# An adapter and expert-MLP kernel on one core: operand splits and loads moved around the boundary between two pairs

### What is the reference?

```python
# adapter, per batch, weights by language id
h = relu(x @ A1[lang] + a1[lang])                     # 512 -> 128
y = x + h @ A2[lang] + a2[lang]                       # 128 -> 512
x = x + layernorm(y) * gamma[lang] + beta[lang]
# MLP, per batch; the last 128 output columns by expert id
h = gelu(x @ W1 + b1)                                 # 512 -> 2048, exact gelu
x = x + concat([h @ W2 + b2, h @ We[e] + be[e]], -1)  # 2048 -> 384 and 128
```

### Which lines change?

For pairs after the first: at the end of step 7 VectorE writes the low parts of B21 where it formed half of T3, and both halves of T3 now come at the head of step 0 of the next pair; ScalarE writes B21's high parts ahead of T2's. ScalarE's queue issues the next pair's first w1 load after the casts of B11 in step 7, where it had stood ahead of the step's first sum. SyncE loads B12 in step 6 instead of step 7. At the end of the first pair VectorE does T1, B11's low parts and the rest of w1's low parts ahead of g's, T2 comes after the C21 sum, and ScalarE does B21's and T2's high parts in the next step. In every pair the second load of the second batch's transposed x (step 2) is issued ahead of w2's.

```diff
--- before.py
+++ after.py
@@ -777,6 +777,12 @@
         act_expert_hi(eng, 1, 0)
         act_expert_hi(eng, 1, 1)
 
+    def act_next_blocks(eng, m):
+        for c in range(2):
+            act_block_hi(eng, m, B21, c)
+        for c in range(2):
+            act_t_hi(eng, m, T2, c)
+
     def act_step(eng, i, m, k):
         if i is first and k == 0:
             return
@@ -789,11 +795,11 @@
             act_g(eng, before(i), GROUPS - 1, C21)
         if i is not first and k < GROUPS - 1:
             load_w1(eng, i, k + 1)
-        if m and k == GROUPS - 1 and i is not first:
-            load_w1(eng, m, 0)
         act_first_sum(eng, i, k)
         if i is first and k % 2 == 1:
             act_w2_hi(eng, k - 1)
+        if k == 0 and before(i) is first:
+            act_next_blocks(eng, i)
         if k == 0 and i is not first:
             for c in range(2):
                 act_t_hi(eng, i, T3, c)
@@ -815,6 +821,7 @@
             if k == GROUPS - 1 and i is not first:
                 for c in range(2):
                     act_block_hi(eng, m, B11, c)
+                load_w1(eng, m, 0)
         act_g(eng, i, k, C11)
         if i is first:
             act_w1_hi(eng, k + 1)
@@ -833,11 +840,8 @@
         act_g(eng, i, k, C22)
         if i is first and k in (3, 5):
             act_w2_hi(eng, k)
-        if m and k == GROUPS - 1:
-            for c in range(2):
-                act_t_hi(eng, m, T2, c)
-            for c in range(2):
-                act_block_hi(eng, m, B21, c)
+        if m and k == GROUPS - 1 and i is not first:
+            act_next_blocks(eng, m)
 
 
 
@@ -1128,6 +1132,12 @@
             dve_sum_u2(eng, i, k)
         dve_sum_c12(eng, i, k)
         dve_sum_c22(eng, i, k)
+        if k == GROUPS - 1:
+            for c in range(2):
+                dve_t1(eng, m, c)
+            for c in range(2):
+                dve_b_lo(eng, m, B11, c)
+            dve_rest_w1_lo(eng)
         dve_g_lo(eng, i, k, C11)
         dve_finishes(eng, m, k)
         if k in ADAPTER_DOWN:
@@ -1158,23 +1168,20 @@
             if k == 4:
                 dve_turns(eng, m, 0, 0)
             return
-        for c in range(2):
-            dve_t1(eng, m, c)
-        for c in range(2):
-            dve_b_lo(eng, m, B11, c)
-        dve_rest_w1_lo(eng)
         dve_w2_lo(eng, k)
+        dve_sum_c21(eng, i, k)
         for c in range(2):
             dve_t2(eng, m, c)
-        dve_sum_c21(eng, i, k)
-        dve_t3(eng, m, 0)
 
     def dve_next_blocks(eng, i):
 
-        dve_t3(eng, i, 1)
-        for of in (B21, B22):
-            for c in range(2):
-                dve_b_lo(eng, i, of, c)
+        for c in range(2):
+            dve_t3(eng, i, c)
+        if before(i) is first:
+            for c in range(2):
+                dve_b_lo(eng, i, B21, c)
+        for c in range(2):
+            dve_b_lo(eng, i, B22, c)
         dve_t4(eng, i, 0)
 
     def dve_step(eng, i, m, k):
@@ -1264,7 +1271,8 @@
             for c in range(2):
                 dve_t2(eng, m, c)
             dve_sum_c21(eng, i, k)
-            dve_t3(eng, m, 0)
+            for c in range(2):
+                dve_b_lo(eng, m, B21, c)
         if not m and last:
             dve_g_lo(eng, i, k, C12)
             dve_g_lo(eng, i, k, C22)
@@ -1710,8 +1718,11 @@
             if i is not first and k == 0:
                 load_xT_pair(eng, m, 0, 0)
                 store(eng, before(i), 0)
+            if m and k == 2:
+                load_xT_pair(eng, m, 1, 2)
             if m and i is not first and k == 6:
                 keep_turned(eng, m, 1, 1)
+                load_blocks(eng, m, B12)
             if k % 2 == 0 and (i is not first or k > 0):
                 if i is first:
                     load_w2_raw(eng, k)
@@ -1721,7 +1732,8 @@
             if i is first and k == 6:
                 keep_turned(eng, m, 1, 1)
             if m and k == GROUPS - 1:
-                load_blocks(eng, m, B12)
+                if i is first:
+                    load_blocks(eng, m, B12)
                 load_blocks(eng, m, B11)
                 load_blocks(eng, m, B22)
                 load_blocks(eng, m, B21)
@@ -1737,8 +1749,6 @@
             if m and k == 1:
                 load_xT_pair(eng, m, 1, 0)
                 load_aw(eng, m, 1, 0, language_b)
-            if m and k == 2:
-                load_xT_pair(eng, m, 1, 2)
             if after and k == GROUPS - 1:
                 load_aw(eng, after, 0, 0, next_language)
         if i is first:
```

### Where does the old version spend its time?

The page is one execution under the profiler, slowest core; times in us unless marked ns, Lnnn a source line. Parts: engine busy times, 40 slices in busy tenths (PEclk is TensorE's granted clock), DMA queues, the critical chain, the costliest instruction groups (busy, mean ns, idle before and its releaser), DMA issues.

```text
span 1441.5 us, 18907 instructions
## 1 busy us (share of the span) xinstructions
PE 1421.8 (99%) x6220; PEld 1164.3 (81%) x6220; DVE 1024.5 (71%) x1645; ACT 522.0 (36%) x842; POOL 689.3 (48%) x644
## 2 busy tenths in 40 slices
PE   9999989999999999999999999999999989999999
PEld 6878878888888887888878888888887878888887
DVE  6999886786866858667686776867767577664434
ACT  4733444232533225332243333432244222432231
POOL 5987466352473425834167342663436634261102
PEclk9999999999999999999999999999999999999999
DMA  7856897456855668466673667735778447654332
GB/s 227 291 169 200 224 327 281 172 170 194 270 206 190 186 196 258 182 222 167 212 274 137 223 179 230 274 139 205 204 203 293 152 154 208 186 216 161 132 110 88
DMA packets 273957, 292.39 MB, mean 203 GB/s; under 512 B 129602, under 2 KB 230722, under 8 KB 265796
## 3 DMA queue, kind: packets, MB, share of 16 engines
q1 hardware_dynamic: 264068, 188.15, 43.6%
q10 hardware_dynamic: 9792, 103.03, 18.9%
HBM read 238.70 MB, written 52.43 MB: 202 GB/s over the span
## 4 chain that ended last, share of the span: by engine, by line
PE 76%; DVE 8%; DMA 5%; issue 4%; POOL 3%; SPq 2%; ACT 1%; DVEq 0%; POOLq 0%; ACTq 0%
PE down L276 13%; PE down L275 13%; PE down L277 13%; PE up_b L275 4%; PE up_b L276 4%; PE up_b L277 4%; DMA bo_raw<-x_turned 4%; PE up_c L275 3%; PE up_c L276 3%; PE up_c L277 3%; PE up_a L276 3%; PE up_a L275 3%; PE up_a L277 3%; DVE bo L1002 2%; DMA xTs_raw<-xT 2%
## 5 line engine op out<-in xcount | busy, mean ns | idle before, releaser
L275 PE MATMUL down<-w,g 128*128 128x512 f32 x1024 | 399.3, 390 | 2.5 <-DVE g L877 2.3
L277 PE MATMUL down<-w,g 128*128 128x512 f32 x1024 | 399.1, 390 | 0.0
L276 PE MATMUL down<-w,g 128*128 128x512 f32 x1024 | 399.0, 390 | 0.0
L1349 POOL TENSOR_TENSOR w<-w_raw,ones 128x256 fp32r<-128x256 f32 x125 | 92.5, 740 | 509.0 <-DMA w_raw<-m_we 508.9
L877 DVE TENSOR_TENSOR g<-g_raw,g 128x512 fp32r<-128x512 f32 x256 | 233.5, 933 | 88.6 <-ACT g L660 88.6
L275 PEld LDWEIGHTS down<-w,g 128*128 128x128 f32 x1024 | 192.7, 188 | 44.3 <-DVE g L877 3.2
L277 PEld LDWEIGHTS down<-w,g 128*128 128x128 f32 x1024 | 192.6, 188 | 40.1
L276 PEld LDWEIGHTS down<-w,g 128*128 128x128 f32 x1024 | 192.6, 188 | 39.6
L660 ACT CAST g<-g_raw 128x512 fp32r<-128x512 f32 x256 | 159.0, 621 | 8.1
L872 DVE TENSOR_TENSOR g_raw<-up_b,s 128x512 f32<-128x512 f32 x63 | 43.4, 689 | 166.2 <-PE up_b L277 162.2
L652 ACT ACTIVATE g_raw<-up_a,m_b_sb 128x512 f32<-128x512 f32 x64 | 44.0, 688 | 283.7 <-PE up_a L277 283.7
(11 more groups left out here) (225 smaller groups left out, 2534.2 us busy)
## 6 DMA issues: line engine op xcount, KB each, us to landing
w<-w_kept ACTq DMA_DIRECT2D x55, 1792.0 KB, 7.9
w<-w_kept SPq DMA_DIRECT2D x56, 768.0 KB, 5.0
w_raw<-m_we SPq DMA_DIRECT2D x128, 128.0 KB, 4.6
out<-resid SPq DMA_DIRECT2D x64, 256.0 KB, 4.8
xTs_raw<-xT SPq DMA_DIRECT2D x56, 256.0 KB, 4.5
xs<-x SPq DMA_DIRECT2D x56, 256.0 KB, 5.7
w_kept<-w SPq DMA_DIRECT2D x8, 1792.0 KB, 8.0
x_turned<-turned SPq DMA_DIRECT2D x112, 128.0 KB, 3.2
```

Source lines behind the costliest of these rows:

```text
L275: eng.matmul(bank, a_hi, b_hi, start=opens, stop=False, skip_group_check=True)
L276: eng.matmul(bank, a_hi, b_lo, start=False, stop=False, skip_group_check=True)
L277: return eng.matmul(bank, a_lo, b_hi, start=False, stop=closes, skip_group_check=True)
L1349: eng.tensor_tensor(hi, values, ones[:, :, :].to_broadcast([P, 2, PART]), ALU.mult).then_inc(pool_eh[b], 1)
```

### How fast was the old version?

| | |
|---|---|
| time, median of 3 runs | 1447.45 us (1444.45 to 1448.21) |
| profiled execution: its own time, its span | 1443.37 us, 1441.5 us |
| TensorE busy | 1421.8 us (99%), 6220 matmuls |
| VectorE, GpSimd, ScalarE busy | 1024.5 us (71%), 689.3 us (48%), 522.0 us (36%) |
| DMA | 292.39 MB, mean 203 GB/s |
| w1 load on ScalarE's queue | 55 of 1792 KB, 7.9 us from issue to landing |
| w2 load on SyncE's queue | 56 of 768 KB, 5.0 us to landing |
| transposed x load | 56 of 256 KB, 4.5 us to landing |
| first product of the third pair starts | 372.57 us |

### What was predicted before the run?

It took TensorE, busy for 99% of the span, as the bound. Gains of 6 + 3 + 2 = 11 us, less 1.5 us for new collisions, took 1447.5 to 1438 us, expected between 1433 and 1446.

### What happened to the run time?

Change in run time: -0.46%.

The changed kernel takes 1433.24 us (median of 17 runs, 1431.38 to 1435.51). Measured beside it, the kernel before takes 1438.18 us (17 runs, 1434.62 to 1448.85). The ratio is 0.9954, 95% interval 0.9936 to 0.9972: faster by about 0.5%. The three runs shown ahead of the prediction all lay high in the range of the kernel before. Of its 17 times ten lie between 1434.62 and 1438.25 and seven between 1444.12 and 1448.85, with nothing between. The changed kernel has no such upper group.

What follows compares the result with a forecast made beforehand.

Steps and rivals of the forecast that it cites:

- Transposed x: Before an up_b product: issuing this late load ahead of w2 starts it some 7 us earlier and gains 6 us.
- the traced stall: TensorE's 4.7 us wait before an up_b product, plus about 1.5 us more for the lower clock in its window.
- The starting time: Time of the kernel before, taken as 1447.5 us in the sum, from which 9.5 us was subtracted.
- The end of the first pair: Reordering VectorE and ScalarE there wins back idle time and clock: 3 of 5.4 us counted as gained.
- the danger of T2's low parts for the S2 product: At the first pair's end these parts move later and may hold that product, so only 3 of 5.4 us counted.
- The forecast 1.7 us of clock: At the first pair's end: mean clock 0.92 over 21 us, worth about 1.7 us more.
- The later boundaries: up_b waits 3.0 us there for u; two B21 subtractions leave, one T3 comes in: 2 us gained.
- The w1 load: Issued after B11's casts, estimated at 361, landing at 369 before the product at 372.6; 1.5 us deducted for new collisions.
- the way to the other side: w1 shares engines, lands in 14 us, stalls TensorE some 3 us at six boundaries: near 1454 us; chance of slower 0.06.

### Why the prediction had the direction right and four of its steps wrong

The main cause: loading transposed x ahead of w2 removes an intermittent stall of TensorE. With this move alone the ratio to the kernel before is 0.9953, that of the whole change is 0.9954; with only this load put back into the changed kernel the ratio is 0.9986, and the long times return. The other parts are larger than they look and nearly cancel: together they take the median down by only 1.7 us. From the kernel with this move alone, at 1434.97 us, the medians run:

| kernel | us | step |
|---|---|---|
| transposed x moved | 1434.97 | |
| and B12 in step 6, w1 behind B11's casts | 1427.49 | -7.5 |
| and the new order at the later boundaries | 1429.72 | +2.2 |
| and the new end of the first pair (the whole change) | 1433.24 | +3.5 |

These kernels were timed in three sets, the second row on another chip, so a step is good to about 1 us (the kernel before, below 1440 us, has medians of 1436.2 to 1436.7 us in the three sets); the kernels' own times spread by 2 to 4 us and do not overlap from one row to the next, but for the first and the last.

Transposed x, forecast at 6 us: right in mechanism and on average. The mean fell by 5.6 us (from 1440.3 over 34 runs to 1434.6 over 12), and the ratio of 0.9953 makes it 6.8 us; the median fell by 2.6 us only. The forecast's own sum for the traced stall, 4.7 us of wait and 1.5 us of clock, holds too: the clock is 0.72 over 6 us behind it, 1.7 us. But the forecast took one traced stall as something that every execution pays. It is paid by some: ten of 17 times of the kernel before lie within 1434.62 to 1438.25 and seven within 1444.12 to 1448.85, and with the load put back into the changed kernel six of 12 times lie at 1440 to 1454. With the load moved, none of 68 times of six kernels is above 1436.3. It behaves like a race. The load, two pieces of 256 KB, went out 0.8 to 1.6 us ahead of w1's 1792 KB on the other queue. In the traced execution five pairs saw it land in about 5 us and one in 10 us; the change sends it 10 us ahead of w1 and also ahead of w2's 768 KB, which stood before it on its own queue, and no run separates the two. The Trainium skill, in "DMA: Bandwidth & Descriptors", section "Queues, rings and completion order", says that a DMA engine takes turns between queues packet by packet; that fits a load in small packets that loses beside large ones: over the whole kernel before, the profile has 188.15 MB in 264068 packets on the one queue, about 0.7 KB each, and 103.03 MB in 9792 packets on the one with w1, about 10.5 KB each. Why one pair loses and the next does not, no run here shows.

The starting time, 1447.45 us: this is the step that set the predicted time too high, 1438 against 1433.24. It was the median of three executions that all lay in the upper group; over 17 the median is 1438.18 us. The gain was set too high as well, 9.5 us against 4.9. The two errors pull opposite ways: from 1438.18 us the same sum would have given 1428.7. That 1433.24 lies just inside the forecast range of 1433 to 1446 is luck.

The end of the first pair, forecast at 3 us gained: wrong in sign. It costs 3.5 us (1433.24 against 1429.72 with that end put back). The forecast counted the waits that would go (1.8 and 1.9 us) and named the danger of T2's low parts for the S2 product, but priced it within its 3 us. It left out what VectorE's work would cost in its new company: four block subtractions took 6.87 us instead of 4.68 beside a GpSimd that now did T2 and T3 in one run, and T4 behind them took 1.75 us instead of 0.68 beside the adapter's weights. TensorE, ahead by then (its 861st matmul starts at 202.19 us, with the old end at 204.98, in the kernel before at 207.24), waited 0.4, 0.9 and 1.8 us in step 0, and 1.6 us in step 1 for a load of transposed x that was now issued 2.9 us later (215.81 against 212.96). The waits of the first end came to 5.9 us, against 4.2 us with the old end. The forecast 1.7 us of clock did not come back either: from 194 to 215 us the granted clock was 0.92 in the trace, as before, and 1.00 in that with the old end put back. With T2 and B21 alone put back the kernel took 1430.78 us, so the postponement is 2.5 of the 3.5 us.

The later boundaries, forecast at 2 us from two B21 subtractions fewer in step 0: this step failed. The new order without the moved loads leaves TensorE's waits at these boundaries where they were (4.2 us against 3.4), and its 1.3 us (1433.64 against 1434.97) is not clear of the difference between two chips. On top of the moved loads it loses 2.2 us. In the traces that is 0.2, 0.2 and 1.2 us of waiting for the u sum at three boundaries, where TensorE waited nowhere. At the longest, near 907 us, VectorE had first waited 1.2 us for ScalarE's high part of B22, and T4's subtraction took 1.78 us beside GpSimd instead of 0.68. Near 546 us the two moved B21 subtractions took 3.3 us beside GpSimd's work on T2, but near 895 us only 1.8 us. How much of the 2.2 us each of these has, no run shows.

The w1 load, forecast as the cost, 1.5 us, with a stall of TensorE as the way to the other side: this step failed in sign. It was issued at 360.97, as estimated at 361, and took 8.0 us, as estimated at 7.9, and TensorE never waited for it. The forecast used B11's earlier landing only to date the issue of w1, and put its worth to VectorE at nothing. With w1 behind it and B12 loaded a step earlier, B11 lands 4.4 us after its issue instead of 9.9 and VectorE no longer waits up to 3.8 us for it in step 7. The two moved loads together are worth 7.5 us, the largest single term; no run separates them. The row was there: ScalarE's 8.46 us wait for B11 stood beside the w1 issue at 354.44, and was read only for the time at which w1 could go.

### What carries over to other kernels?

When a large load and a small one that is wanted soon share the DMA engines, send the small one well ahead and the large one only as early as its own need asks: two such moves gave here all that was gained (the second together with a block load put one step earlier), and the large load lost nothing by going some 4.5 us later in its step (0.5 us ahead of the first sum before, 4.1 us behind it after). Moving work of an engine that is busy beside a neighbour it contends with is priced by its duration in that company (1.78 us), not by its duration alone (0.68 us). And a stall seen once in a trace is weighed by how many executions have it, which the list of single times shows before any experiment.

### What did the runs show of the hardware beyond what was expected?

The same load of transposed x, issued 0.8 to 1.6 us ahead of w1, landed after about 5 us in five pairs and after 8 and 10 us (its two halves) in the sixth of one execution. And TensorE's clock did not answer alike to like stalls. The kernel with transposed x moved alone and the one with the first end put back both idle 1.8 and then 1.8 or 1.9 us at the end of the first pair, and the first of them is granted 0.92 of full speed over the 21 us from 194 us on, the other 1.00:

```profile
194.00:215.00 21.00, 18.32 (x72) 14.69 (x73) 19.11 (x27) 9.32 (x17) 15.10 (x11) 0.92 0.85 309
```

```profile
194.00:215.00 21.00, 18.68 (x81) 14.81 (x80) 17.95 (x26) 9.16 (x16) 13.95 (x11) 1.00 0.84 306
```

The one ran 72 matmuls there, the other 81. Between these two traces the clock makes about 1.7 us at that place (21 x 0.08), and not the order of the work. It changes from execution to execution: the granted clock of the whole run is 1.000 in 7 of 12 runs of the first kernel and 6 of 11 of the second, and the mean is 0.9995 in both, so their medians do not differ by it. With the new end of the first pair it is 1.000 in none of the changed kernel's 17 runs, mean 0.9988. What decides it in a single execution the runs do not show.
